# Unit vectors turned by VectorE in 32x32 blocks and projected per block of tokens

**Profile.** The page is one execution under the profiler, slowest core; times in us unless marked ns, Lnnn a source line. Parts: engine busy times, 40 slices in busy tenths (PEclk is TensorE's granted clock), DMA queues, the critical chain, the costliest instruction groups (busy, mean ns, idle before and its releaser), DMA issues.

```text
span 1463.8 us, 33414 instructions
## 1 busy us (share of the span) xinstructions
PE 1401.7 (96%) x12928; PEld 876.2 (60%) x12928; DVE 964.7 (66%) x2208; ACT 620.2 (42%) x1092; POOL 300.1 (20%) x542
## 2 busy tenths in 40 slices
PE   5699999999999999999999999999999999999987
PEld 3464746657475665746657475665747657474654
DVE  3776666767666675666667666685666667666663
ACT  2536154362624526164362724536163362615421
POOL 4312040310404022040400404022040401304010
PEclk8799999999999999999999999999999999999999
DMA  4000000000000000000010000000000000000000
GB/s 121 4 1 15 2 29 0 0 29 0 29 0 15 14 0 29 0 29 0 0 29 0 29 0 29 0 0 29 0 29 0 0 29 0 29 0 15 2 15 15
DMA packets 21827, 20.63 MB, mean 14 GB/s; under 512 B 3112, under 2 KB 21416, under 8 KB 21800
## 3 DMA queue, kind: packets, MB, share of 16 engines
q1 hardware_dynamic: 21536, 20.26, 4.5%
q10 hardware_dynamic: 264, 0.00, 0.0%
HBM read 11.86 MB, written 8.39 MB: 14 GB/s over the span
## 4 chain that ended last, share of the span: by engine, by line
PE 80%; DVE 9%; ACT 6%; issue 3%; POOL 1%; DMA 0%; ACTq 0%; DVEq 0%; POOLq 0%
PE fring L901 29%; PE fring L913 7%; PE ring L955 7%; PE ring L859 6%; PE o_ps L984 5%; PE ring L937 4%; PE ring L1012 4%; PE s_ps L1002 3%; PE ring L965 3%; PE o_ps L989 3%; PE fring L885 2%; PE ring L925 2%; ACT feat L494 2%; ACT feat L507 2%; PE o_ps L885 1%
## 5 line engine op out<-in xcount | busy, mean ns | idle before, releaser
L901 PE MATMUL fring<-h,w 128*128 128x512 f16 x2048 | 467.5, 379 | 7.8 <-ACT xT L451 7.8
L901 PEld LDWEIGHTS fring<-h,w 128*128 128x128 f16 x2048 | 193.0, 98 | 272.1 <-issue 55.9
L661 DVE TENSOR_TENSOR probs<-ring,causal 128x512 f32<-128x512 f32 x256 | 161.6, 677 | 139.7 <-PE ring L955 139.6
L363 POOL TENSOR_TENSOR rn_t<-rn 128x64 f32<-128x64 f32 x96 | 28.2, 294 | 1001.9 <-DVE ssq L654 996.9
L617 DVE SCALAR_TENSOR_TENSOR h<-fring,h 128x512 f16<-128x512 f32 x192 | 131.2, 689 | 149.1 <-ACT h L432 147.3
L432 ACT ACTIVATE h<-fring 128x512 f16<-128x512 f32 x192 | 114.0, 594 | 205.2 <-PE fring L901 186.9
L859 PE MATMUL ring<-wqkv_sb,xT 128*128 128x512 f32 (+1 forms) x512 | 175.7, 492 | 5.2 <-DVE qk L631 3.2
L760 DVE TENSOR_SCALAR feat<-ring,cst 128x512 f32<-128x512 f32 x128 | 97.8, 805 | 100.3 <-PE ring L937 100.3
L955 PE MATMUL ring<-feat 64*128 64x128 f32 x2048 | 151.3, 287 | 6.2 <-DVE probs L661 5.9
L955 PEld LDWEIGHTS ring<-feat 64*128 64x128 f32 x2048 | 126.7, 190 | 24.0 <-issue 12.6
L859 PEld LDWEIGHTS ring<-wqkv_sb,xT 128*128 128x128 f32 x512 | 94.3, 191 | 78.0 <-issue 64.5
(11 more groups left out here) (123 smaller groups left out, 1797.3 us busy)
## 6 DMA issues: line engine op xcount, KB each, us to landing
x_land<-in_x SPq DMA_DIRECT2D x16, 512.0 KB, 4.0
out<-y SPq DMA_DIRECT2D x16, 512.0 KB, 3.1
h<-in_k SPq DMA_DIRECT2D x1, 1024.0 KB, 7.9
wqkv_sb<-in_Wqkv SPq DMA_DIRECT2D x1, 768.0 KB, 6.1
h<-in_k SPq DMA_DIRECT2D x1, 512.0 KB, 5.3
bqkv_sb<-in_bqkv SPq DMA_DIRECT2D x1, 384.0 KB, 6.7
om<-in_omega SPq DMA_DIRECT2D x16, 4.0 KB, 3.5
wout_sb<-in_Wout SPq DMA_DIRECT2D x1, 256.0 KB, 2.9
```

Source lines behind the costliest of these rows:

```text
L661: tt(probs[:, 2 * half + odd, :, :], ring[n % RING][:, :].rearrange("p (h t) -> p h t", h=4), causal[:, :].unsqueeze(1).to_broadcast([P, 4 ...
L901: ins = mm(fring[n % F_RING][:, :], w1[:, k, m * P:(m + 1) * P], h0[:, k, part, :], start=(k + part == 0), stop=(k == HT - 1 and part == 1))
```

**Old kernel.**

| | value |
|---|---|
| median of three runs | 1467.89 us |
| profiled execution, its own time | 1465.54 us |
| span in the profile | 1463.8 us |
| TensorE matmul busy | 1401.7 us (96%) |
| TensorE weight load busy | 876.2 us (60%) |
| VectorE busy | 964.7 us (66%) |
| ScalarE busy | 620.2 us (42%) |
| GpSimd busy | 300.1 us (20%) |
| granted TensorE clock, mean | 0.986 |
| chain that ended last, share on TensorE | 80% |
| VectorE transpose, 128x512 float32, mean of one | 709 ns |
| ScalarE copy of one bank to `xnT`, mean of one | 610 ns |

**Computes.**

```python
# EMBED = 256, HEADS = 16, HD = 16, M = 32, R = 2, all float32
def _features(x, omega, quad_nodes, quad_weights):
    B, H, T, D = x.shape
    xn = x / jnp.maximum(jnp.linalg.norm(x, axis=-1, keepdims=True), 1e-12)
    proj = jnp.einsum('bhtd,rhdm->rbhtm', xn, omega)
    s = quad_nodes[:, None, None, None, None]
    arg = jnp.clip(proj * jnp.sqrt(2.0 * jnp.maximum(s, 0.0)) - s, -20.0, 20.0)
    feat = jnp.exp(arg) / np.sqrt(M)
    feat = feat * jnp.sqrt(jnp.maximum(quad_weights, 0.0))[:, None, None, None, None]
    return jnp.transpose(feat, (1, 2, 3, 0, 4)).reshape(B, H, T, R * M)

q, k, v = split(x @ Wqkv + bqkv)            # 16 heads of 16 channels
qf, kf = _features(q, ...), _features(k, ...)
# causal linear attention, in chunks of 128 tokens:
# out_t = qf_t . sum_(s<=t) kf_s v_s / max(qf_t . sum_(s<=t) kf_s, 1e-6)
x = layernorm(x + out @ Wout + bout)
h = s0 * (concat[x, -x] @ sign(k0)); h = 2 * relu(h)    # to 1024
h = s1 * (h @ sign(k1));             h = 2 * relu(h)    # 1024 to 1024
x = layernorm(x + s2 * (h @ sign(k2)))                   # to 256
```

**Patch.** The unit vectors are turned by VectorE, one instruction per token tile, in blocks of 32x32 each in its place: partition 32 b + i of `xnb` then holds channel i of a pair for the tokens of block b of a tile. A projection takes the 32 rows of block b and one pair: a matmul of 32 rows by 128 columns (four tiles of 32 tokens). Each of the four row groups needs `omega` for all eight pairs, so `om` is loaded with it four times. Each bank now holds one block of tokens of four pairs. The turns on TensorE, the copies by ScalarE and four of the 54 uses of the ring go.

```diff
--- before.py
+++ after.py
@@ -59,24 +59,20 @@
     return 1 + 2 * t
-def use_unit(g):
-    return 8 + g
 def use_feat(g, j):
-    return 12 + 4 * g + j
+    return 8 + 4 * g + j
 def use_score(c, half, odd):
-    return [(28, 30), (34, 36), (40, 42), (47, 49)][c][half] + odd
+    return [(24, 26), (30, 32), (36, 38), (43, 45)][c][half] + odd
 def use_kf(c, half):
-    return (32, 38, 45)[c] + half
+    return (28, 34, 41)[c] + half
 def use_proj(c):
-    return (44, 51, 52, 53)[c]
+    return (40, 47, 48, 49)[c]
@@ -86,7 +82,7 @@
 BY_ACT, BY_DVE = (0, 1), (2, 3)
-USES = 54
+USES = 50
 def turns(bank):
@@ -148,7 +144,7 @@
         bqkv_sb = sb("bqkv_sb", [P, 3 * EMBED])
         bout_sb = sb("bout_sb", [P, EMBED])
-        om = sb("om", [P, 2, P])
+        om = sb("om", [P, PAIRS, P])
         ident = sb("ident", [P, P])
         causal = sb("causal", [P, P])
         cst = sb("cst", [P, 48])
@@ -164,7 +160,8 @@
         v = sb("v", [P, TT, PAIRS, 4 * HD])
         xn = sb("xn", [P, TT, 2 * EMBED])
-        xnT = sb("xnT", [P, 4, T])
+        xnb = sb("xnb", [P, TT, 2 * EMBED])
         feat = sb("feat", [P, PAIRS, 2, T])
         kf = sb("kf", [P, TT - 1, PAIRS, P])
@@ -283,6 +280,13 @@
         def col(n, w=1):
             return cst[:, n:n + w]
+        def features(g, b):
+            half, w = GROUPS[g]
+            return feat[:, 4 * half:4 * half + 4, w, :].rearrange("p j (t b i) -> p b j t i", b=4, i=2 * HD)[:, b]
+        def projected(g, b):
+            return ring[use_feat(g, b) % RING][:, :].rearrange("p (j t i) -> p j t i", j=4, t=TT)
         @block.sync
         def _(sp):
@@ -291,12 +295,12 @@
             sp.dma_start(bqkv_sb[:, :], bqkv.partition_broadcast(P)).then_inc(wqkv_loaded, 16)
             sp.wait_ge(om_cleared, 1)
-            for j in range(4):
+            for b in range(4):
                 for hl in range(2):
                     for r in range(R):
-                        at = 2 * HD * j + HD * hl
+                        at = 2 * HD * b + HD * hl
                         sp.dma_start(om[at:at + HD, :, FD * hl + M * r:FD * hl + M * (r + 1)],
-                                     omega[r].rearrange("(half j two) d m -> j two d half m", half=2, two=2)[j][hl]
+                                     omega[r].rearrange("(p two) d m -> two d p m", two=2)[hl]
                                      ).then_inc(om_loaded, 16)
             sp.dma_start(wout_sb[:, :, :], wout.rearrange("(k p) n -> p k n", p=P)).then_inc(w_loaded, 16)
             sp.dma_start(bout_sb[:, :], bout.partition_broadcast(P)).then_inc(w_loaded, 16)
@@ -478,12 +482,6 @@
                     hidden_first(range(HT), f)
                     hidden(0, f)
                     hidden(1, f)
-                if a is not None:
-                    for g in range(4):
-                        n = use_unit(g)
-                        filled(act, n, a)
-                        act.activation(xnT[:, g, :], ring[n % RING][:, :], ACT.Copy
-                                       ).then_inc(ring_drained[n % RING], 1)
                 if f is None:
                     act.wait_ge(om_ready, 1)
                 for g, (half, w) in enumerate(GROUPS):
@@ -491,12 +489,12 @@
                         for j in BY_ACT:
                             n = use_feat(g, j)
                             filled(act, n, a)
-                            act.activation(feat[:, 4 * half + j, w, :], ring[n % RING][:, :], ACT.Relu,
+                            act.activation(features(g, j), projected(g, j), ACT.Relu,
                                            bias=col(TOP), scale=col(NEG_SQRT2S)
                                            ).then_inc(ring_drained[n % RING], 1)
                         for j in BY_ACT:
                             taken(use_feat(g, j), a)
-                            act.activation(feat[:, 4 * half + j, w, :], feat[:, 4 * half + j, w, :], ACT.Exp,
+                            act.activation(features(g, j), features(g, j), ACT.Exp,
                                            bias=col(BIAS_K if w else BIAS_Q), scale=-1.0
                                            ).then_inc(feat_exp, 1)
                     if f is not None:
@@ -653,6 +651,10 @@
                 ts(ssq[:, part, :], ssq[:, part, :], -0.5, None, ALU.mult).then_inc(rn_guessed, 1)
+            def turn_unit(t, a):
+                dve.wait_ge(xn_ready, a * TT + t + 1)
+                nc.vector.transpose(xnb[:, t, :], xn[:, t, :]).then_inc(unit_turned, 1)
             def mask(c, half, a):
                 for odd in range(2):
                     n = use_score(c, half, odd)
@@ -749,24 +751,31 @@
                     guess_norms(1, range(2, 4), a, steps)
                 if f is not None:
                     hidden_first(range(2, HT), f)
+                if a is not None:
+                    turn_unit(0, a)
+                    turn_unit(1, a)
                 if f is not None:
                     hidden(0, f)
+                if a is not None:
+                    turn_unit(2, a)
+                    turn_unit(3, a)
+                if f is not None:
                     hidden(1, f)
                 for g, (half, w) in enumerate(GROUPS):
                     if a is not None:
                         for j in BY_DVE:
                             n = use_feat(g, j)
                             filled(dve, n, a)
-                            ts(feat[:, 4 * half + j, w, :], ring[n % RING][:, :], col(NEG_SQRT2S), col(NODE),
+                            ts(features(g, j), projected(g, j), col(NEG_SQRT2S), col(NODE),
                                ALU.mult, ALU.add).then_inc(ring_drained[n % RING], 1)
                         for j in BY_DVE:
                             n = use_feat(g, j)
                             dve.wait_ge(ring_drained[n % RING], a * turns(n % RING) + n // RING + 1)
-                            ts(feat[:, 4 * half + j, w, :], feat[:, 4 * half + j, w, :], ARG_MAX, -ARG_MAX,
+                            ts(features(g, j), features(g, j), ARG_MAX, -ARG_MAX,
                                ALU.min, ALU.max).then_inc(feat_clipped, 1)
                         for at, j in enumerate(BY_ACT):
                             dve.wait_ge(feat_exp, a * 2 * PAIRS + 4 * g + at + 1)
-                            ts(feat[:, 4 * half + j, w, :], feat[:, 4 * half + j, w, :],
+                            ts(features(g, j), features(g, j),
                                float(np.exp(-ARG_MAX)) if w else col(LO_Q),
                                float(np.exp(ARG_MAX)) if w else col(HI_Q), ALU.max, ALU.min
                                ).then_inc(feat_ready, 1)
@@ -914,28 +923,23 @@
                                  start=(k + part == 0), stop=(k == HT - 1 and part == 1))
                 ins.then_inc(f_filled[n % F_RING], 1)
-            def turn_unit(g, a):
+            def project_group(g, a):
                 half, w = GROUPS[g]
-                n = use_unit(g)
-                bank_free(n, a)
-                for t in range(TT):
-                    if g == 0:
-                        pe.wait_ge(xn_ready, a * TT + t + 1)
-                    ins = turn(ring[n % RING][:, t * P:(t + 1) * P],
-                               xn[:, t, w * EMBED + half * P:w * EMBED + (half + 1) * P], ident[:, :])
-                ins.then_inc(ring_filled[n % RING], 1)
-            def project_group(g, a):
-                half, w = GROUPS[g]
-                taken(use_unit(g), a)
+                if g == 0:
+                    pe.wait_ge(unit_turned, a * TT + TT)
                 for j in range(4):
-                    n = use_feat(g, j)
-                    bank_free(n, a)
-                    rows = slice(2 * HD * j, 2 * HD * (j + 1))
-                    ins = mm(ring[n % RING][:, :], om[rows, half, :], xnT[rows, g, :], start=True, stop=True)
-                    ins.then_inc(ring_filled[n % RING], 1)
+                    at = w * EMBED + 2 * HD * (4 * half + j)
+                    for b in range(4):
+                        n = use_feat(g, b)
+                        if j == 0:
+                            bank_free(n, a)
+                        rows = slice(2 * HD * b, 2 * HD * (b + 1))
+                        ins = mm(ring[n % RING][:, j * P:(j + 1) * P], om[rows, 4 * half + j, :],
+                                 xnb[rows, :, at:at + 2 * HD], start=True, stop=True)
+                        if j == 3:
+                            ins.then_inc(ring_filled[n % RING], 1)
             def scores(c, half, a):
@@ -943,10 +947,9 @@
                 for j in range(4):
                     p = 4 * half + j
                     if c == 0:
-                        if j in BY_ACT:
-                            pe.wait_ge(feat_ready, a * 8 + 4 * half + 2 + j + 1)
-                        else:
-                            pe.wait_ge(feat_exp, a * 2 * PAIRS + 8 * half + 4 + j + 1)
+                        if j == 0:
+                            pe.wait_ge(feat_ready, a * 8 + 4 * half + 4)
```

(4 more changed lines are left out.)

**After the run.** Change in run time: -1.7%.

The kernel takes 1443.69 us after the change (median of four runs, 1443.38 to 1443.93), against 1467.99 us before (four runs, 1467.86 to 1469.56). The ratio is 0.9834, with a 95% interval of 0.9819 to 0.9848: 24.3 us faster. The forecast was 1462 us with a range of 1446 to 1500, so the direction was right, the size a quarter of the real one, and the range too high by 2.3 us.

A forecast was written before the change was run, and what follows sets the result against it. The prediction took TensorE, busy for 96% of the span, as the bound. Its terms, -1.9 + 1.1 + 0.45 = -0.35 us per element, times 16, gave -6 us, so 1462 us, range 1446 to 1500 us.

The forecast's parts named there:

- What bounds the kernel: Whole kernel: only TensorE time per batch element counts; four new VectorE transposes and four removed ScalarE copies give next to nothing.
- The turns: On TensorE: 16 transposes of the unit vectors per batch element go, which saves 1.9 us per element.
- The price of the narrow projections: TensorE projections: 32 instructions of 128 columns at 40 ns, 1.35 us per group, 1.1 us more per element.
- The coarse wait at the scores: Second half of the scores on TensorE: can no longer start with its first pairs, about 0.45 us more per element.
- 62 ns per instruction: Projections, the strongest opposite case: short instructions with own weight loads stay this dear in four row groups, giving 1504 us.

**Why the prediction had the direction and missed the size.**

**The main cause.** The kernel is bound by TensorE, which has a matmul under way for 95% of the span. The change takes 16 turns per batch element away from it, 1.75 us of its time, and nearly all of that stays gained. With the turns moved to VectorE and the projections as wide as before, the kernel took 1440.0 us, 27 to 28 us less than before, and 16 x 1.75 are 28. The narrow projections and the later start of the scores give a few microseconds back, and 1443.7 us is left.

**What bounds the kernel: right.** The prediction said that only time on TensorE counts, and that the new VectorE transposes and the ScalarE copies that go would hardly matter. Four ScalarE copies per element, put back beside the change, cost 34.8 us of ScalarE time and moved the kernel by about 1 us, to 1444.75, with the same loop turn. VectorE works 42 us more (1006.9 against 964.7) and still waits 1.55 us for MLP tiles behind each pair of transposes. The Trainium skill, "VectorE: DVE Perf Modes", section "The three transpose paths", says that VectorE turns 32x32 blocks only, and that a turn on TensorE ends in PSUM. The traces agree on the second: before, four ScalarE copies per element, 610 ns each, took the turned vectors out of PSUM; after, there are none. The first is why the new layout has one block of tokens in each row group.

**The turns: nearly right.** The prediction took 1.9 us per element from their busy time; start to start they held TensorE for 1.75 us. Busy time carries the tail of the last matmul, which the next one overlaps.

**The price of the narrow projections: the step that failed.** The prediction put 40 ns on each of the 32 narrow instructions of a group, 1.35 us in all, and so 1.1 us more per element. A group takes 1.11 us, against 1.07 for eight wide instructions: 0.16 us per element, four times 0.04. With each projection issued twice, 64 instructions took 2.00 us, so that one costs 28 ns and 0.22 us per group is fixed. The kernel before held this number: its wide group took 1.07 us, and eight instructions of 512 columns are as many columns as 32 of 128. If the stream sets the time, both cost the same, and only a limit on issue or on weight loads could make the narrow ones dearer. The prediction put one in, as an estimate between that and the 73 ns of busy time that it read from instructions in two row groups.

That price does not carry over, because instructions overlap across row groups. In one row group they start 112 ns apart in every order tried; with four row groups in alternation four of them share these 112 ns, with two row groups two. With the same 32 instructions, one row group after the other, a group takes 2.75 us and the kernel 1535.0 us; two row groups at a time, 1.65 us and 1471.9 us; all four in alternation, 1.11 us and 1443.7 us. So the order of two loops is worth 91 us here, and in the wrong order the change would have been a clear loss. The output bank changes together with the row group in all three, so that the runs do not tell the two apart.

The Trainium skill, "TensorE: Matmul & The Clock Gate", section "The mechanism", says that a weight load overlaps matmuls in flight only where its row group differs from theirs. The traces agree in part: weight loads of different row groups start 7 ns apart, and those of one row group 112 ns apart. But within one row group, too, a load starts 2 to 3 ns after a matmul and lasts 187 ns, longer than the 112 ns to the next matmul, so that the trace has them under way together; its matmul ends are modelled.

**The coarse wait at the scores: right in kind, too dear.** The prediction charged 0.45 us per element because the second half of the scores now waits for the last exponential. The wait is there, 0.72 us long in each loop turn. But before the change TensorE had stood idle for 0.56 us directly behind the scores, for a ScalarE copy at the end of the same chain, and that idle time went. The prediction had left it out. In both kernels TensorE gets past this point a little after ScalarE's last work. With wide projections and the coarse wait the kernel took 1441.6 us, against 1440.0 without that wait, and a loop turn 85.85 us against 85.71: about 0.1 us per element.

**The sum.** Forecast: -1.9 + 1.1 + 0.45 = -0.35 us per element. Read from the traces: -1.75 for the turns, +0.12 for the first three groups of projections, +0.15 for the last group and the scores behind it, together -1.48 us, and a loop turn went from 87.48 to 85.98 us. Sixteen times 1.48 are 23.7 us, and 24.3 were measured. So the direction came from the right term, but with both costs too dear only 0.35 us of it was left, and the forecast gave a slower kernel a chance of 0.40. The range was built up towards the dear end, with 62 ns per instruction, for which no run here shows a cause. Its low end of 1446 us left no room for a group that costs no more than the wide one: -1.9 + 0.45 alone, times 16, give 1445 us.

**What to carry to other kernels.**

On a saturated TensorE, first ask how many columns the array has to stream, counted per set of row groups that work at once; here, splitting wide matmuls into narrow ones kept that number, with neighbouring instructions in different row groups and banks. Write the loop over row groups innermost. Before charging a new wait in full, look for the idle time that already stands behind it on the same chain: here a wait that moved ahead of another one mostly replaced it.

**What the runs showed of the hardware.**

- A float32 matmul instruction of 128 columns in 32 rows, with a weight load of its own, starts 112 ns after the one before it in the same row group. In four row groups it costs 28 ns, and in two at a time or one after the other 45 and 86 ns on average, less than 56 and 112 because the next row groups start before the last are through (0.22 us per group is set aside in the first two). A price from one count of row groups does not hold for another.
- The weight loads do not keep it above 28 ns, although each lasts about 190 ns. The groups of weight loads, with the change and with one row group after the other (last numbers: busy us, mean ns of one):

```profile
L939 PEld LDWEIGHTS ring<-xnb,om 32*128 32x128 f32 x2048 | 67.7, 194 | 43.4 <-issue 37.8
```

```profile
L938 PEld LDWEIGHTS ring<-xnb,om 32*128 32x128 f32 x2048 | 174.9, 194 | 37.6 <-issue 37.6
```

One load lasts as long in both, but the time in which any load is under way is 67.7 us in one and 174.9 in the other. 2048 loads of 194 ns are 397 us, so 5.9 loads are under way at once in the first and 2.3 in the second.
- ScalarE and VectorE instructions that write blocks of 32 float32 with gaps took as long as on whole rows: the exponentials at the end of a group 719 ns against 716 before, the clips on VectorE 418 ns in both.
